# The first steps of a fused adaLN block: conditioning vector and scaling rows as one small tile, a new order on three engines

## Chip, cores and metric

The kernel runs on the eight cores of one Trainium2 chip; each core does the same work on its own 512 tokens, and no data pass between cores. A core has a matrix engine (TensorE, PE in the profile; PEld are its weight loads), a vector engine (VectorE, DVE), ScalarE (ACT), GpSimd (POOL), SyncE (SP), which here only issues transfers, and 16 DMA engines. ScalarE and GpSimd can issue transfers too. Each engine works through its own instructions in program order and waits on semaphores for the others. Times are microseconds (us). The metric is the device time of the slowest core.

## The reference

Cut to what matters (layernorm without weights, exact GELU, two of eight experts per token):

```python
mod = (silu(c) @ wmod).reshape(B, 6, 1, D)           # sa, ca, ga, sb, cb, gb
ga = sign(ga) * maximum(abs(ga), 0.25); gb likewise
h = layernorm(x) * (1 + ca) + sa
scale = h[:, ::S // 4].reshape(B, -1)                # 4 rows of 128: one factor per key
p = softmax((h @ k.T) * scale, axis=-1)              # 512 keys
x = x + ga * (p @ v)
h = layernorm(x) * (1 + cb) + sb
x = x + gb * moe_top2_of_8(h)                        # W1 128x512, exact gelu, W2 512x128 per expert
```

There are 4 batches of 1024 tokens with D = 128; two cores share a batch. The factor of a key comes from the normalised and modulated values of four tokens of the batch, called scaling rows here: 4 rows of 128 values give 512 factors.

## The kernel before

One core holds its 512 tokens as four tiles of 128. The first stage makes the modulation and the keys; then come attention over the four tiles, the second normalisation and gating, and eight experts in turn, each with an up and a down product in two rounded parts. The order of every engine is written out by hand, with a semaphore for each step; no scheduler moves anything.

Inputs of the first stage and their transfers: SyncE issues `first` (line 208), `wm_first` (209, the first two of six modulation matrices), `k` (210), two parts of `late` (211 and 212, the other four modulation matrices, the values, biases), then the eight expert weights (214). ScalarE issues `x`, the tokens (475). `first` is a tile of 128 partitions and 129 columns: columns 0 to 127 hold the four scaling rows, repeated 32 times over the partitions, of which the kernel uses partitions 0 to 3 (`xk_sb`); column 128 is the conditioning vector `c`, one value per partition (`c_col`).

The steps, by engine:

- ScalarE loads the table of the exponential (478), computes exp(-c) from `c_col` (483), later copies the transposed keys out of PSUM (`kraw`, 497) and makes `ht`, the modulated tokens, from transposed ones (501).
- DVE (lines 594 to 662) takes the statistics of the scaling rows (595, 599, 603), with the steps of `sil` = c / (1 + exp(-c)) in between (597, 601, 605), then statistics of token tiles 0 to 2 (609), their aggregates (614), the normalised scaling rows `xkh` (635), an epsilon add for tiles 0 and 1 (619), statistics and aggregates of tile 3 and 2, the copies of the modulation columns `mod` out of PSUM (641, 642), the second epsilon add, the key factors `kfac` (647), the normalised tokens `xh` of tiles 0 and 1 (624), the product `kT` (652) and `xh` of tiles 2 and 3.
- GpSimd makes the identity and takes the reciprocal roots (236 for the scaling rows, 241 for the tokens).
- TensorE runs 9 matmuls on the identity whose results nobody reads (`fill`, 282), the modulation columns (296), the transpose of `xkh` (299), of the keys (286), of `kfac` spread over 128 columns (304), of `xh` (286), four more modulation products on `late` (341, 343), and then the first score matmul (319, `scores(0)`), which waits for `kT` and `ht`. A float32 matmul shows as two passes in the profile.

The opening of TensorE's program in the old form:

```python
pe.wait_ge(s["ident_ready"], 1)
fill(FILL_START, ps_fill)
pe.wait_ge(wm_first_in, 16)
pe.wait_ge(s["sil_ready"], 1)
```

Of the kernel before, what the change touches and what calls it, by code (L numbers as in the profile page):

```python
# [6 lines left out]
ALU = mybir.AluOpType  # L7
ACT = mybir.ActivationFunctionType
# [4 lines left out]
P = 128  # L13
NCORES = 8
EPS = 1e-5


FILL_START, FILL_NORM = 9, 2


def adaln_block(nc, first, x, wm_first, k, late, w, gates, out):
# [8 lines left out]


    _, TT, D = x.shape
    KC = k.shape[1]
    E, _, HW = w.shape
    H = HW // 2
    HC = H // P
    T = KC * P
    GT = TT * P
    C_COL = D
    WM_B = 0  # L40
    V_COL = WM_B + 4 * D
    B1_COL = V_COL + KC * D
# [3 lines left out]
    NL = BR_COL + E  # L46
    SA, CA, SB, CB, GB = range(5)
# [4 lines left out]
    NMSK = 2  # L52
    LOW_POOL = 2
    HI_BY_DMA = 5
    assert D == P and T == GT == H and late.shape[1] == NL and first.shape[1] == C_COL + 1 and HC == TT == KC == 4

    with ExitStack() as ctx:
        def sb(name, shape, dt=F32):
            return ctx.enter_context(nc.sbuf_tensor(name, shape, dt))

        def sem(name):
            return ctx.enter_context(nc.semaphore(name))


        x_sb = sb("x_sb", [P, TT, D])
        first_sb = sb("first_sb", [P, first.shape[1]])
        wm_first_sb = sb("wm_first_sb", [P, 2 * D])
        k_sb = sb("k_sb", [P, KC, D])
        late_sb = sb("late_sb", [P, NL])
# [5 lines left out]
        ident = sb("ident", [P, P])  # L75
# [3 lines left out]
        mod = sb("mod", [P, 5])  # L79
# [3 lines left out]
        kst = sb("kst", [KC, 6])  # L83
        kmv = sb("kmv", [KC, 2])
        krs = sb("krs", [KC, 2])
        xkh = sb("xkh", [KC, D])
# [40 lines left out]
        outT = sb("outT", [P, GT])  # L127

        xk_sb = first_sb[0:KC, 0:D]
        c_col = first_sb[:, C_COL:C_COL + 1]  # L130

        WM_SA, WM_CA = (wm_first_sb[:, i * D:(i + 1) * D] for i in range(2))
        WM_GA, WM_SB, WM_CB, WM_GB = (late_sb[:, WM_B + i * D:WM_B + (i + 1) * D] for i in range(4))
# [7 lines left out]
        ps = [ctx.enter_context(nc.psum_tensor(f"ps{i}", [P, GT], F32)) for i in range(8)]  # L141
        ps_mod, ps_kfac, ps_ga, ps_k = ps[0], ps[1], ps[2], ps[4]
# [11 lines left out]
        NO = len(ps_o)  # L154
        ps_last = (ps_o[(E - 1) % NO], ps_o[E % NO])
        ps_fill, ps_fill2 = ps[5], ps[7]
        ps_kcols = ps[7]

        first_in, x_in, wm_first_in, k_in = map(sem, ("first_in", "x_in", "wm_first_in", "k_in"))
# [2 lines left out]
        gbc_in = [sem(f"gbc_in{e}") for e in range(E)]  # L162
        whi_in = {e: sem(f"whi_in{e}") for e in range(HI_BY_DMA, E)}
        gates_out = sem("gates_out")
        names = """zeroed ident_ready cexp c1 crec sil_ready mod_ps mod_ready mod2_copied mod2_step gb_ready mod2_ready
            ga_ps ga_step ga_ready k_stat k_aggr k_var k_rstd xkh_ready kfac_ps kfac_ready kraw_ps kraw_ready kcols_ps kT_ready
            vg_ready stat1 aggr1 var1 rstd1 xhat1 ht_ps ht_ready scores_ready nmax_ready exp_done pt_ps pt_ready
            av_done rinv_ready x2_done stat2 aggr2 var2 rstd2 xhat2 h2_ps h2_ready h2_hi h2_split x2T_ps
# [3 lines left out]
        s = {n: sem(n) for n in names}  # L172
# [4 lines left out]
        def half(h):  # L177
            return slice(h * HALF, (h + 1) * HALF)
# [25 lines left out]
        with nc.Block() as block:  # L204

            @block.sync
            def _(sp):
                sp.dma_start(first_sb[:, :], first).then_inc(first_in, 16)
                sp.dma_start(wm_first_sb[:, :], wm_first).then_inc(wm_first_in, 16)
                sp.dma_start(k_sb[:, :, :], k).then_inc(k_in, 16)  # L210
                sp.dma_start(late_sb[:, 0:V_COL], late[:, 0:V_COL]).then_inc(wm_in, 16)
                sp.dma_start(late_sb[:, V_COL:NL], late[:, V_COL:NL]).then_inc(late_in, 16)
                for e in range(E):
                    sp.dma_start(wraw[:, e, :], w[e]).then_inc(w_in[e], 16)

                sp.wait_ge(s["gT_ready"], 1)
                sp.dma_start(gates, gT[:, :]).then_inc(gates_out, 16)
                sp.wait_ge(gates_out, 16)
                for e in range(E):
                    sp.dma_start(gbc[:, e, :], gates[e:e + 1, :].to_broadcast([P, GT])).then_inc(gbc_in[e], 16)  # L220
                for i in range(2):
                    sp.wait_ge(s["outT_done"], i + 1)
                    sp.dma_start(out[:, half(i)], outT[:, half(i)]).then_inc(s["out_done"], 16)
                sp.wait_ge(s["out_done"], 32)
# [54 lines left out]
            def _(pe):  # L279
                def fill(n, to):  # L280
                    for _ in range(n):
                        pe.matmul(to[:, 0:P], ident[:, :], ident[:, :], start=True, stop=True)  # L282

                def turn(to, of, tiles=TT):
                    for t in range(tiles):
                        mm = pe.transpose(to[:, tile(t)], of[:, t, :], ident[:, :])  # L286
                    return mm


                pe.wait_ge(s["ident_ready"], 1)  # L290
# [182 lines left out]
            @block.scalar  # L473
            def _(act):
                act.dma_start(x_sb[:, :, :], x).then_inc(x_in, 16)

                def table(func, at):
                    act.activation(warm[:, at:at + 1], mhalf[:, 0:1], func)

                act.wait_ge(s["zeroed"], 1)  # L480
                table(ACT.Exp, 0)
                act.wait_ge(first_in, 16)
                act.activation(sil[:, 0:1], c_col, ACT.Exp, scale=-1.0).then_inc(s["cexp"], 1)


# [7 lines left out]
                    act.activation(whi[:, e, :], wraw[:, e, :], ACT.Copy).then_inc(s["w_hi_act"], 1)  # L493


                act.wait_ge(s["kraw_ps"], 1)
                act.activation(kraw[:, :], ps_k[:, :], ACT.Copy).then_inc(s["kraw_ready"], 1)
                act.wait_ge(s["mod_ready"], 1)
# [93 lines left out]
            def _(dve):  # L592

                dve.wait_ge(first_in, 16)
                dve.bn_stats(kst[:, :], xk_sb).then_inc(s["k_stat"], 1)
                dve.wait_ge(s["cexp"], 1)
                dve.tensor_scalar(sil[:, 1:2], sil[:, 0:1], 1.0, None, ALU.add).then_inc(s["c1"], 1)
                dve.wait_ge(s["k_stat"], 1)
                dve.bn_aggr(kmv[:, :], kst[:, :]).then_inc(s["k_aggr"], 1)
                dve.wait_ge(s["c1"], 1)  # L600
                dve.reciprocal(sil[:, 2:3], sil[:, 1:2]).then_inc(s["crec"], 1)
                dve.wait_ge(s["k_aggr"], 1)
                dve.tensor_scalar(krs[:, 0:1], kmv[:, 1:2], EPS, None, ALU.add).then_inc(s["k_var"], 1)
                dve.wait_ge(s["crec"], 1)
                dve.tensor_tensor(sil[:, 3:4], c_col, sil[:, 2:3], ALU.mult).then_inc(s["sil_ready"], 1)


                def statistics(t):
                    dve.bn_stats(st[:, 0, t, :], x_sb[:, t, :]).then_inc(s["stat1"], 1)

                def variances(h):
                    for t in range(h * HT, (h + 1) * HT):
                        dve.wait_ge(s["stat1"], t + 1)
                        dve.bn_aggr(mv[:, 0, t, :], st[:, 0, t, :]).then_inc(s["aggr1"], 1)

                def add_eps(h):
                    t = slice(h * HT, (h + 1) * HT)
                    dve.wait_ge(s["aggr1"], (h + 1) * HT)
                    dve.tensor_scalar(veps[:, 0, t], mv[:, 0, t, 1], EPS, None, ALU.add).then_inc(s["var1"], 1)

                def normalize(h):
                    dve.wait_ge(s["rstd1"], h + 1)
                    for t in range(h * HT, (h + 1) * HT):
                        op = dve.tensor_scalar(xh[:, 0, t, :], x_sb[:, t, :], mv[:, 0, t, 0:1], rstd[:, 0, t:t + 1],
                                               ALU.subtract, ALU.mult)
                    op.then_inc(s["xhat1"], 1)
# [1 line left out]
                dve.wait_ge(x_in, 16)  # L628
                statistics(0)
                statistics(1)  # L630
                statistics(2)
                variances(0)

                dve.wait_ge(s["k_rstd"], 1)
                dve.tensor_scalar(xkh[:, :], xk_sb, kmv[:, 0:1], krs[:, 1:2], ALU.subtract, ALU.mult).then_inc(s["xkh_ready"], 1)
                add_eps(0)
                statistics(3)
                variances(1)

                dve.wait_ge(s["mod_ps"], 1)  # L640
                dve.tensor_copy(mod[:, SA:SA + 1], ps_mod[:, SA * P:SA * P + 1])
                dve.tensor_scalar(mod[:, CA:CA + 1], ps_mod[:, CA * P:CA * P + 1], 1.0, None, ALU.add).then_inc(s["mod_ready"], 1)
                add_eps(1)

                dve.wait_ge(s["kfac_ps"], 1)
                dve.wait_ge(s["mod_ready"], 1)
                dve.tensor_scalar(kfac[:, :], ps_kfac[:, 0:KC], mod[:, CA:CA + 1], mod[:, SA:SA + 1],
                                  ALU.mult, ALU.add).then_inc(s["kfac_ready"], 1)
                normalize(0)
                dve.wait_ge(s["kraw_ready"], 1)  # L650
                dve.wait_ge(s["kcols_ps"], 1)
# [288 lines left out]
```

## Time and profile before

| what | us |
|---|---|
| median of 2 runs (75.11 to 75.44) | 75.28 |
| the profiled execution | 75.38 |
| its span on the slowest core (72.7 to 73.5 over the cores) | 73.5 |
| TensorE busy | 66.1 (90%) |
| DVE busy | 57.8 (79%) |
| ScalarE busy | 52.1 (71%) |
| GpSimd busy | 13.2 (18%) |

The span runs from the first to the last instruction of a core. Busy shares are averages over the whole span; the change touches only the first stage, about the first 10 us, so the rows below are read from there. Times in rows count from the start of the span of the core named. A row of a timeline has its start, its length, engine, line, operation and, in brackets, how long the engine was idle ahead of it and what ended that.

### The profile page before, as it was taken

To read this page: it belongs to the slowest core of one execution; us is meant where nothing else is said; L and a number is where in the kernel's file an instruction comes from. 1 tells how busy PE (TensorE), PEld (TensorE's weight loads), DVE (VectorE), ACT (ScalarE), POOL (GpSimd) and SP (SyncE) were. 2 spreads that over 40 slices of the span, in tenths; PEclk is the share of its full clock that TensorE was granted. 3 is DMA by queue.
4 is the path that set the end of the run, shared out by engine and by line. 5 is a ranking of instruction groups with operands and counts; after the bars stand their busy time and mean duration, and the time that the engine had idled before them with its cause. 6 is when DMAs were issued, how large, how long until landed. Compare 5 with 4: busy or idle time off the path is not lost.

```text
span 73.5 us, 1447 instructions; the slowest of 8 cores (72.7 to 73.5 us)
## 1 busy us (share of the span) xinstructions
PE 66.1 (90%) x357; PEld 55.2 (75%) x357; DVE 57.8 (79%) x125; ACT 52.1 (71%) x81; POOL 13.2 (18%) x24
## 2 busy tenths in 40 slices
PE   0998789997999998999999999999999999999900
PEld 0997853596989897887888888888888888889900
DVE  0086497987589848979983989979999997999860
ACT  1610326896995998997999996999999996990000
POOL 3033302415364998000000000000000000000000
PEclk9999999999999999999999999999999999999999
DMA  0688999999840001999124889500000000000022
GB/s 0 222 97 243 305 310 310 343 350 285 319 189 16 4 0 27 292 241 267 47 55 109 273 272 256 181 0 0 0 0 0 9 4 0 0 0 0 0 71 72
DMA packets 3911, 9.50 MB, mean 129 GB/s; under 512 B 440, under 2 KB 952, under 8 KB 3904
## 3 DMA queue, kind: packets, MB, share of 16 engines
q1 hardware_dynamic: 3328, 7.58, 34.8%
q0 software_dynamic: 432, 1.57, 8.2%
q10 hardware_dynamic: 144, 0.26, 1.0%
q8 instruction: 3, 0.05, 0.3%
q14 instruction: 4, 0.03, 0.2%
HBM read 9.14 MB, written 0.28 MB: 128 GB/s over the span
## 4 chain that ended last, share of the span: by engine, by line
PE 70%; DVE 8%; DMA 8%; ACT 4%; issue 4%; SPq 1%; DVEq 0%; ACTq 0%
PE ps L431 9%; PE ps L432 9%; PE ps L433 9%; PE ps L385 9%; PE ps L389 8%; PE ps L386 8%; DMA k_sb<-k 8%; PE ps L337 5%; PE ps L319 5%; PE ps L286 4%; DVE splo L770 3%; ACT sphi L549 1%; DVE msk L889 1%; ACT gel L538 1%; DVE kT L652 1%
## 5 line engine op out<-in xcount | busy, mean ns | idle before, releaser
L538 ACT ACTIVATE gel<-ps,late_sb 128x512 f32<-128x512 f32 (+1 forms) x36 | 21.4, 637 | 2.4 <-PE ps L389 2.4
L770 DVE TENSOR_TENSOR splo<-gel,sphi 128x1024 fp32r<-128x1024 f32 x16 | 19.6, 1226 | 3.8 <-ACT sphi L549 3.5
L549 ACT ACTIVATE sphi<-gel 128x1024 fp32r<-128x1024 f32 x14 | 14.8, 1063 | 1.7
L431 PE MATMUL ps<-sphi,wlo 128*128 128x512 f32 (+1 forms) x40 | 14.0, 349 | 0.2 <-DVE splo L770 0.2
L432 PE MATMUL ps<-splo,whi 128*128 128x512 f32 (+1 forms) x40 | 13.9, 348 | 0.0
L433 PE MATMUL ps<-sphi,whi 128*128 128x512 f32 (+1 forms) x40 | 13.9, 346 | 0.0
L385 PE MATMUL ps<-h2hi,wlo 128*128 128x512 f32 (+1 forms) x34 | 12.9, 383 | 0.2 <-ACT gel L538 0.2
L386 PE MATMUL ps<-h2hi,whi 128*128 128x512 f32 (+1 forms) x34 | 12.3, 367 | 0.0
L389 PE MATMUL ps<-h2lo,whi 128*128 128x512 f32 (+1 forms) x34 | 11.7, 372 | 0.0
L431 PEld LDWEIGHTS ps<-sphi,wlo 128*128 128x128 f32 x40 | 7.5, 189 | 1.5 <-issue 0.3
L432 PEld LDWEIGHTS ps<-splo,whi 128*128 128x128 f32 x40 | 7.6, 189 | 1.1
L433 PEld LDWEIGHTS ps<-sphi,whi 128*128 128x128 f32 x40 | 7.6, 189 | 1.0
L802 DVE TENSOR_TENSOR wlo<-wraw,whi 128x512 fp32r<-128x512 f32 x12 | 7.9, 681 | 0.0
L385 PEld LDWEIGHTS ps<-h2hi,wlo 128*128 128x128 f32 x34 | 6.4, 187 | 2.0 <-issue 0.7
L386 PEld LDWEIGHTS ps<-h2hi,whi 128*128 128x128 f32 x34 | 6.4, 188 | 1.1
L389 PEld LDWEIGHTS ps<-h2lo,whi 128*128 128x128 f32 x34 | 5.9, 187 | 1.2
L254 POOL TENSOR_TENSOR wlo<-wraw,whi 128x512 fp32r<-128x512 f32 x4 | 6.1, 1527 | 4.2 <-DVE whi L682 2.2
L282 PE MATMUL ps<-ident 128*128 128x128 f32 x22 | 4.8, 400 | 1.9 <-POOL ident L231 1.9
L282 PEld LDWEIGHTS ps<-ident 128*128 128x128 f32 x22 | 4.4, 305 | 1.9 <-issue 1.9
L778 DVE SCALAR_TENSOR_TENSOR msk<-ps,late_sb,gbc 128x512 f32<-128x512 f32 x7 | 5.2, 745 | 0.0
L337 PE MATMUL ps<-vg,gel 128*128 128x128 f32 x32 | 4.2, 281 | 0.4 <-ACT gel L511 0.4
L319 PE MATMUL ps<-kT,ht 128*128 128x512 f32 x8 | 4.2, 612 | 0.4 <-DVE kT L652 0.4
(109 smaller groups left out, 84.1 us busy)
## 6 DMA issues: line engine op xcount, KB each, us to landing
wraw<-w SPq DMA_DIRECT2D x8, 512.0 KB, 11.4
gbc<-gates SPq DMA_DIRECT2D x8, 256.0 KB, 7.1
whi<-w POOLq DMA_DIRECT2D x3, 512.0 KB, 7.0
late_sb<-late SPq DMA_DIRECT2D x1, 284.0 KB, 6.7
x_sb<-x ACTq DMA_DIRECT2D x1, 256.0 KB, 3.1
k_sb<-k SPq DMA_DIRECT2D x1, 256.0 KB, 5.6
late_sb<-late SPq DMA_DIRECT2D x1, 256.0 KB, 5.9
out<-outT SPq DMA_DIRECT2D x2, 128.0 KB, 1.9
```

The source lines that it names most:

```text
L282: pe.matmul(to[:, 0:P], ident[:, :], ident[:, :], start=True, stop=True)
L319: pe.matmul(ps_s[t][:, :], ht[:, tile(t)], kT[:, :], start=True, stop=True).then_inc(s["scores_ready"], 1)
L385: pe.matmul(ps_u[j][:, c], wlo[:, e, tile(j)], h2hi[:, c], start=True, stop=False)
L386: pe.matmul(ps_u[j][:, c], whi[:, e, tile(j)], h2hi[:, c], start=False, stop=False)
L389: pe.matmul(ps_u[j][:, c], whi[:, e, tile(j)], h2lo[:, c], start=False, stop=True).then_inc(s["u_ready"], 1)
L431: pe.matmul(to[:, c], lo, sphi[:, e % 2, j, c], start=(j == 0), stop=False)
L432: pe.matmul(to[:, c], hi, splo[:, e % 2, j, c], start=False, stop=False)
L433: mm = pe.matmul(to[:, c], hi, sphi[:, e % 2, j, c], start=False, stop=(j == HC - 1))
L538: act.activation(gel[:, e % 2, j, c], (ps_early[j] if e == 1 and j < 2 else ps_u[j])[:, c], ACT.Gelu, bias=b1c[:, n:n + 1]).then_inc(s["ge ...
L549: act.activation(split_part(sphi, e, part), split_part(gel, e, part), ACT.Copy).then_inc(s["sp_hi_act"], 1)
L770: dve.tensor_tensor(split_part(splo, e, part), split_part(gel, e, part), split_part(sphi, e, part).bitcast(F32), ALU.subtract).then_inc(s[ ...
L802: dve.tensor_tensor(wlo[:, e, c], wraw[:, e, c], whi[:, e, c].bitcast(F32), ALU.subtract).then_inc(s["w_lo_dve"], 1)
```

## The change

- `first` becomes a tile of 5 rows and 128 columns: four scaling rows and `c` as a fifth row. TensorE transposes it into PSUM, and `c_col` is now the fifth column there; ScalarE's exponential waits for this transpose (`cT_ps`), not for the transfer.
- The transfer of `k` moves from SyncE's queue to ScalarE's, behind `x`. SyncE issues the `late` parts and the expert weights one place earlier.
- The 9 fills become 2 ahead of the new transpose, 3 behind it, and 2 ahead of the key transposes: 7 in all.
- The two copies of `mod` out of PSUM move from DVE to ScalarE, ahead of `kraw`.
- On DVE the statistics of the scaling rows come in one piece, then `sil`, then `xkh`; the statistics of tiles 0 and 1 with their epsilon add follow; `kfac` comes next, and the statistics of tiles 2 and 3 behind it.

```diff
-FILL_START, FILL_NORM = 9, 2
+FILL_FIRST, FILL_START, FILL_KEYS, FILL_NORM = 2, 3, 2, 2
-        c_col = first_sb[:, C_COL:C_COL + 1]
+        c_col = ps[6][:, KC:KC + 1]
@@ SyncE
                 sp.dma_start(wm_first_sb[:, :], wm_first).then_inc(wm_first_in, 16)
-                sp.dma_start(k_sb[:, :, :], k).then_inc(k_in, 16)
@@ TensorE
                 pe.wait_ge(s["ident_ready"], 1)
+                fill(FILL_FIRST, ps_fill)
+                pe.wait_ge(first_in, 16)
+                pe.transpose(ps[6][:, 0:KC + 1], first_sb[:, :], ident[0:KC + 1, 0:KC + 1]).then_inc(s["cT_ps"], 1)
                 fill(FILL_START, ps_fill)
...
+                fill(FILL_KEYS, ps_fill)
                 pe.wait_ge(k_in, 16)
@@ ScalarE
                 act.dma_start(x_sb[:, :, :], x).then_inc(x_in, 16)
+                act.dma_start(k_sb[:, :, :], k).then_inc(k_in, 16)
...
-                act.wait_ge(first_in, 16)
+                act.wait_ge(s["cT_ps"], 1)
                 act.activation(sil[:, 0:1], c_col, ACT.Exp, scale=-1.0).then_inc(s["cexp"], 1)
...
+                act.wait_ge(s["mod_ps"], 1)
+                act.activation(mod[:, SA:SA + 1], ps_mod[:, SA * P:SA * P + 1], ACT.Copy)
+                act.activation(mod[:, CA:CA + 1], ps_mod[:, CA * P:CA * P + 1], ACT.Copy, bias=1.0).then_inc(s["mod_ready"], 1)
                 act.wait_ge(s["kraw_ps"], 1)
@@ the host's packing
-        first = np.concatenate([np.tile(scaling, (P // len(scaling), 1)), c[b][:, None]], axis=1)
+        first = np.concatenate([scaling, c[b][None]], axis=0)
```

DVE's opening, from the statistics of the tokens on to `kT`, before (`st` and `mv` are statistics and aggregates of the token tiles, `veps` the epsilon add, `xkh` the scaling rows, `mod` the modulation columns):

```order
L609 BN_STATS st<-x_sb 128x6 x3
L614 BN_AGGR mv<-st 128x2 x2
L635 TENSOR_SCALAR xkh<-first_sb,kmv,krs 4x128
L619 TENSOR_SCALAR veps<-mv 128x2
L609 BN_STATS st<-x_sb 128x6
L614 BN_AGGR mv<-st 128x2 x2
L641 COPY mod<-ps 128x1
L642 TENSOR_SCALAR mod<-ps 128x1
L619 TENSOR_SCALAR veps<-mv 128x2
L647 TENSOR_SCALAR kfac<-ps,mod 128x4
L624 TENSOR_SCALAR xh<-x_sb,mv,rstd 128x128 x2
L652 TENSOR_TENSOR kT<-kraw,ps 128x512
```

and the same stretch of DVE in the change:

```order
L613 TENSOR_SCALAR xkh<-first_sb,kmv,krs 4x128
L617 BN_STATS st<-x_sb 128x6 x2
L622 BN_AGGR mv<-st 128x2 x2
L627 TENSOR_SCALAR veps<-mv 128x2
L644 TENSOR_SCALAR kfac<-ps,mod 128x4
L617 BN_STATS st<-x_sb 128x6 x2
L622 BN_AGGR mv<-st 128x2 x2
L627 TENSOR_SCALAR veps<-mv 128x2
L632 TENSOR_SCALAR xh<-x_sb,mv,rstd 128x128 x2
L653 TENSOR_TENSOR kT<-kraw,ps 128x512
```

The copies of `mod` are gone from DVE; two statistics, two aggregates and one epsilon add, which stood ahead of `kfac`, now stand between `kfac` and `xh`.

TensorE's opening in the change (line 280 is the fills, 291 the new transpose, 297 the modulation, 284 the transposes of keys and tokens, 306 that of `kfac`):

```order
L280 MATMUL ps<-ident 128x128 x2
L291 MATMUL ps<-ident,first_sb 128x5
L280 MATMUL ps<-ident 128x128 x3
L297 MATMUL ps<-sil,wm_first_sb 128x128 x2
L300 MATMUL ps<-ident,xkh 128x4
L280 MATMUL ps<-ident 128x128 x2
L284 MATMUL ps<-ident,k_sb 128x128 x4
L306 MATMUL ps<-ident,kfac 128x128 x4
L284 MATMUL ps<-ident,xh 128x128 x2
```

Before, nine fills stood in one piece ahead of the modulation, and nothing between the transposes of `xkh` and of the keys. Behind this stretch the order of every engine is as it was.

## Rows read from the trace of the kernel before

**Rows 1.** Spans of the cores, with the mean granted TensorE clock:

```profile
core 0: 73.0 us, clock 0.991
core 4: 73.5 us, clock 1.000
```

**Rows 2.** The chain that ended last, core 4: start, us, what:

```profile
1.50 0.42 SPq L209
...
1.98 5.63 DMA k_sb<-k
...
7.75 0.64 PE ps L286 x4
...
10.18 1.10 PE ps L319 x2
```

**Rows 3.** Timeline of core 0: start, us, engine, line, operation [idle before]:

```profile
4.68 0.20 ACT L483 ACTIVATE sil<-first_sb 128x1 f32<-128x1 f32 x1 [1.65 <-DMA first_sb<-first]
...
4.99 0.15 DVE L597 TENSOR_SCALAR sil<-sil 128x1 f32<-128x1 f32 x1
...
5.52 0.16 DVE L605 TENSOR_TENSOR sil<-first_sb,sil 128x1 f32<-128x1 f32 x1
...
5.66 0.57 POOL L236 TENSOR_TENSOR krs<-krs,mhalf 4x1 f32<-4x1 f32 x1 [3.87 <-DVE krs L603]
5.79 0.93 PEld L296 LDWEIGHTS ps<-sil,wm_first_sb 128*128 128x128 f32 x4
...
6.67 0.27 DVE L609 BATCH_NORM_STATS2 st<-x_sb 128x6 f32<-128x128 f32 x1
...
7.14 0.16 DVE L641 COPY mod<-ps 128x1 f32<-128x1 f32 x1
...
7.33 0.17 DVE L619 TENSOR_SCALAR veps<-mv 128x2 f32<-128x2 f32 x1
7.51 0.28 DVE L647 TENSOR_SCALAR kfac<-ps,mod 128x4 f32<-128x4 f32 x1
7.71 0.60 DVE L624 TENSOR_SCALAR xh<-x_sb,mv,rstd 128x128 f32<-128x128 f32 x2
...
8.66 0.69 DVE L652 TENSOR_TENSOR kT<-kraw,ps 128x512 f32<-128x512 f32 x1 [0.36 <-PE ps L304]
...
8.96 0.56 ACT L501 ACTIVATE ht<-ps,mod 128x256 f32<-128x256 f32 x1 [0.54 <-PE ps L286]
...
9.67 1.10 PE L319 MATMUL ps<-kT,ht 128*128 128x512 f32 x2
```

**Rows 4.** DMA issues of core 4: count, KB each, us from issue to landing:

```profile
x_sb<-x ACTq DMA_DIRECT2D x1, 256.0 KB, 3.1
k_sb<-k SPq DMA_DIRECT2D x1, 256.0 KB, 5.6
...
wm_first_sb<-wm_first SPq DMA_DIRECT2D x1, 128.0 KB, 3.0
```

**Rows 5.** Waits of SyncE's queue, core 4: us in total, times, longest:

```profile
SPq L218 <- DMA gates<-gT: 1.1, 1, 1.1
```

**Rows 6.** Timeline of core 4, the opening:

```profile
1.06 0.40 ACTq L475 DMA_DIRECT2D x_sb<-x  x1
...
1.55 1.28 ACT L478 ACT_TABLE_LOAD   x1 [1.55 <-POOL ident L229]
...
1.94 4.18 PE L282 MATMUL ps<-ident 128*128 128x128 f32 x18 [1.94 <-POOL ident L231]
...
6.82 0.22 PE L299 MATMUL ps<-ident,xkh 4*128 4x4 f32 x1
```

**Rows 7.** DMA issues of core 3:

```profile
wm_first_sb<-wm_first SPq DMA_DIRECT2D x1, 128.0 KB, 4.2
```

**Rows 8.** DMA issues of core 5:

```profile
wm_first_sb<-wm_first SPq DMA_DIRECT2D x1, 128.0 KB, 3.9
```

**Rows 9.** Timeline of core 6, weight loads of line 296:

```profile
5.58 0.53 PEld L296 LDWEIGHTS ps<-sil,wm_first_sb 128*128 128x128 f32 x4
```

More of the change, by code:

```diff
@@ L38, in adaln_block @@
     GT = TT * P
-    C_COL = D
     WM_B = 0
@@ L54, in adaln_block @@
     HI_BY_DMA = 5
-    assert D == P and T == GT == H and late.shape[1] == NL and first.shape[1] == C_COL + 1 and HC == TT == KC == 4
+    assert D == P and T == GT == H and late.shape[1] == NL and first.shape == (KC + 1, D) and HC == TT == KC == 4
     with ExitStack() as ctx:
@@ L65, in adaln_block @@
         x_sb = sb("x_sb", [P, TT, D])
-        first_sb = sb("first_sb", [P, first.shape[1]])
+        first_sb = sb("first_sb", [KC + 1, D])
         wm_first_sb = sb("wm_first_sb", [P, 2 * D])
@@ L164, in adaln_block @@
         gates_out = sem("gates_out")
-        names = """zeroed ident_ready cexp c1 crec sil_ready mod_ps mod_ready mod2_copied mod2_step gb_ready mod2_ready
+        names = """zeroed ident_ready cexp cT_ps c1 crec sil_ready mod_ps mod_ready mod2_copied mod2_step gb_ready mod2_ready
             ga_ps ga_step ga_ready k_stat k_aggr k_var k_rstd xkh_ready kfac_ps kfac_ready kraw_ps kraw_ready kcols_ps kT_ready
@@ L595, in _ @@
                 dve.bn_stats(kst[:, :], xk_sb).then_inc(s["k_stat"], 1)
+                dve.wait_ge(s["k_stat"], 1)
+                dve.bn_aggr(kmv[:, :], kst[:, :]).then_inc(s["k_aggr"], 1)
+                dve.wait_ge(s["k_aggr"], 1)
+                dve.tensor_scalar(krs[:, 0:1], kmv[:, 1:2], EPS, None, ALU.add).then_inc(s["k_var"], 1)
                 dve.wait_ge(s["cexp"], 1)
                 dve.tensor_scalar(sil[:, 1:2], sil[:, 0:1], 1.0, None, ALU.add).then_inc(s["c1"], 1)
-                dve.wait_ge(s["k_stat"], 1)
-                dve.bn_aggr(kmv[:, :], kst[:, :]).then_inc(s["k_aggr"], 1)
                 dve.wait_ge(s["c1"], 1)
                 dve.reciprocal(sil[:, 2:3], sil[:, 1:2]).then_inc(s["crec"], 1)
-                dve.wait_ge(s["k_aggr"], 1)
-                dve.tensor_scalar(krs[:, 0:1], kmv[:, 1:2], EPS, None, ALU.add).then_inc(s["k_var"], 1)
                 dve.wait_ge(s["crec"], 1)
                 dve.tensor_tensor(sil[:, 3:4], c_col, sil[:, 2:3], ALU.mult).then_inc(s["sil_ready"], 1)
+                dve.wait_ge(s["k_rstd"], 1)
+                dve.tensor_scalar(xkh[:, :], xk_sb, kmv[:, 0:1], krs[:, 1:2], ALU.subtract, ALU.mult).then_inc(s["xkh_ready"], 1)
                 def statistics(t):
@@ L630, in _ @@
                 statistics(1)
-                statistics(2)
                 variances(0)
-                dve.wait_ge(s["k_rstd"], 1)
-                dve.tensor_scalar(xkh[:, :], xk_sb, kmv[:, 0:1], krs[:, 1:2], ALU.subtract, ALU.mult).then_inc(s["xkh_ready"], 1)
                 add_eps(0)
[L637 to L643, printed above, removed]
                 dve.wait_ge(s["kfac_ps"], 1)
@@ L648, in _ @@
                                   ALU.mult, ALU.add).then_inc(s["kfac_ready"], 1)
+                statistics(2)
+                statistics(3)
+                variances(1)
+                add_eps(1)
                 normalize(0)
```

## Prediction

> **What bounds the kernel now.** I began with the spans of the eight cores. The time is that of the slowest core, number 4, with 73.5 us; core 0 needs 73.0 [rows 1]. The execution as a whole took 75.38 us, so 1.9 us lie outside the span. Next I looked for the first instruction that all cores share behind the changed stage: the first score matmul, `scores(0)`, line 319. On core 4 it starts at 10.18 [rows 2], on core 0 at 9.67 [rows 3]. What follows it takes 73.5 - 10.18 = 63.3 us on core 4 and 73.0 - 9.67 = 63.3 us on core 0. So whatever the opening gains or loses at `scores(0)` on the slowest core arrives unchanged at the end, and only the first 10 us matter.
>
> What ends last before `scores(0)` differs by core. On core 4 it is the keys: the chain that ended last runs from the issue of `k_sb` at 1.98 over 5.63 us of transfer to 7.61, then the transposes at 7.75, and by way of the copy `kraw` and the product `kT` to the scores at 10.18 [rows 2], which is landing + 2.57 us. On core 0 the keys are there in time, and the limit is the conditioning chain: `first_sb` lands, ScalarE starts the exponential at 4.68, the vector engine (DVE) finishes `sil` from 5.52, TensorE loads weights for the modulation at 5.79, DVE copies it at 7.14, `kfac` starts at 7.51, the normalisation `xh` at 7.71, ScalarE's `ht`, made from its transpose, at 8.96, the scores at 9.67 [rows 3]. On this core the last thing the scores wait for is `ht`: 8.96 + 0.56 = 9.52. `kT` would be there at 8.66 + 0.69 = 9.35. A gain must therefore shorten both chains, since the slowest of eight cores counts.
>
> **The change part by part.** *The small tile.* `first` shrinks from 64.5 KB to 2.5 KB. It is issued first of all, with `x`, at 1.06 [rows 6], and on core 0 its users start at 4.68 [rows 3]. The trace has no load this small. From below, the last wait for the 16 KB of gates behind their issue is 1.1 us [rows 5], so the landing is not before 2.2; from above, it is not after the present 4.6. I take 3.0, nearer the small transfer. The new transpose then costs a wait, a weight load and a 5-column pass. The like of it, `xkh`, takes 0.22 us [rows 6]. With about 0.1 us of semaphore on either side the exponential could start 0.5 us after the landing, at 3.5.
>
> *The second issue on ScalarE's queue.* The issue of `x` takes 0.40 us, and only then does the table load of 1.28 us start, at 1.55 [rows 6]. The key issue adds 0.45 us ahead of it: the table is loaded at 3.3, the warming call of 0.2 us ends at 3.5, and the exponential starts no earlier than 3.55. This is just as late as the transpose allows, so an earlier landing brings nothing, and one at 3.5 would make it 4.0.
>
> *Until the modulation matmul.* From the exponential to the weight load of line 296 it is 5.79 - 4.68 = 1.11 us [rows 3]; the key statistics, now ahead of it in DVE's order, end some 0.7 us after the landing and fit beside the transpose and the exponential. DVE then waits for the key root on GpSimd, 0.57 us [rows 3], before the statistics of `x` queued behind it; these end near 5.9, still ahead of `kfac` (below). That gives 4.66 for the modulation, against 5.79. The three fills behind the transpose, six passes of 0.21 us (18 in 4.18 us with the last one's tail [rows 6]), end at about the same time, 4.65. But the matmul also needs its weights `wm_first`. They are issued at 1.50 [rows 2] and land 3.0 us later on core 4 [rows 4], 4.2 on core 3 [rows 7] and 3.9 on core 5 [rows 8]: 4.5, 5.7 and 5.4. They lose 64.5 KB of traffic ahead of them. At the 448 KB that `first`, `wm_first` and `x` bring between roughly 2.1 and 4.5, that is 62/448 x 2.4 = 0.35 us, and 0.4 with their small rows; bounds are nothing and 0.6. So the weights come at 4.1 (core 4) to 5.3 (core 3). Taking the second latest, core 5, the modulation starts at 5.0 + 0.15 = 5.15; the floor for all cores is 4.66.
>
> *From there to `kfac`.* The present way is 1.35 us from weight load to the copy by DVE [rows 3]; the chain keeps that (1.30 to 1.35). The two copies move to ScalarE: one more operation of 0.2 us, of which I count 0.13 as its spacing, and 0.31 us from a ScalarE start to a dependent DVE start (4.68 to 4.99 [rows 3]). `kfac` then starts 1.35 + 0.13 + 0.31 = 1.79 us after the weight load: at 6.94 for 5.15, 6.45 for the floor. Today it starts at 7.51 on core 0. So far the change gains 0.6 to 1.0 us.
>
> *What now stands between `kfac` and the scores.* Here most of it is given back. Before, the normalisation followed `kfac` after 0.20 us, since all four statistics were done while DVE waited for the modulation. In the new order two statistics, two aggregates and an epsilon add stand between them. Cost from core 0: `kfac` to the first 0.20, to the second 0.20, from the start of a last statistic to the add 7.33 - 6.67 = 0.66, from the add to the next instruction 0.15, where 7.33 to 7.51 is 0.18 with one wait more [rows 3]. That is 1.21 instead of 0.20, a loss of 1.01 us. Normalisation to scores stays 9.67 - 7.71 = 1.96. The scores now start 1.21 + 1.96 = 3.17 us after `kfac` instead of 2.16. Nothing covers this: DVE works in program order, and TensorE's transpose of `xh`, then `ht`, wait for it. The eight short matmul passes on `late_sb`, which stand on TensorE between the transpose of `xh` and the scores, run beside `ht` as they do now.
>
> *Sum.* Modulation at 5.15 + 1.79 + 3.17 = 10.11, against 10.18: -0.07 us. With the lower ends (spacing 0.10, copies 1.30, add 0.11) it is 9.99: -0.19. With the floor 4.66 it is 9.50 to 9.62: about -0.6. With weights as late as today on core 3, 5.7 + 0.15, it is 10.81: +0.6. I take -0.15 and set it against the profiled execution, 75.38 us, which lies 0.10 above the median 75.28: 75.2 us.
>
> *The keys.* Moved to ScalarE's queue they are issued at 1.50 instead of 1.98, behind `x` alone, and share the engines with `late_sb`, which was behind them before. They landed 5.6 us after their issue on core 4, while `x` with as many bytes took 3.1 [rows 4]. No row ties the slow stretch to a queue. If they land by 7.4 they hide behind the chain above (7.4 + 2.57 = 9.97). The lower bound is 0.5 us gained, 7.1 on core 4; the upper is today's 7.6 or later. A rule of the Trainium skill speaks against this edit: its page DMA: Bandwidth & Descriptors, section Issuing engines are not separate DMA queues, says that transfers of all issuing engines end up interleaved on the same 16 DMA engines, so that a second issuing engine saves only issue time. By that rule core 4's keys come 0.48 us earlier and no more, and its scores at 9.7, ahead of the chain above; by the rows I get the same order, so the sum stands.
>
> **The rivals.** *The gain is whole* (0.15): weights land by 4.5 on every core, the floor holds, `scores(0)` at 9.5 to 9.6, 74.7 us. For it: core 4's weights land at 4.5 even now [rows 4]; against: core 3's at 5.7 [rows 7], and the slowest counts.
>
> *The keys stay last* (0.10): sharing with `late_sb` costs what the earlier issue gives; landing at 7.9 in place of 7.6 makes the scores 10.47 and the time 75.7. It decides from a landing of 7.55 on. For it: 256 KB took 5.6 us [rows 4]; against: `x` shared its stretch with `wm_first` and was quick.
>
> *The clock* (0.17), on the slower side. The granted clock of core 4 reads 1.00 over the span [rows 1], but by its durations TensorE works at the lower of its two levels (1.2 GHz) at first: four weight loads of line 296 take 0.93 us on core 0 [rows 3] and 0.53 on core 6 [rows 9], where 2.4 GHz had come by then. Ahead of the rise TensorE had worked without a break from 1.94 on, 18 passes in 4.18 us [rows 6]. The change puts two waits into this stretch, for `first` near 2.9 and for the weights at up to 5.3. If the rise comes only near 10 us on some core, the ten passes ahead of the scores (`xh` and `late_sb`) take 0.21 instead of half as much each, 1.0 us in all, of which I let 0.3 hide beside `ht`. That is +0.7: 75.9 us. If it stays low through the scores, their eight passes, 1.10 us for two [rows 3], take twice as long, up to 4 us more, partly behind the softmax: 77 us or more. For it: two breaks; against: nine in ten of the stretch remain filled.
>
> **How the numbers follow.** The forecast, 75.2, has 0.58; its own range is 74.9 to 75.5. The whole gain has 0.15, the keys 0.10, the clock 0.17. The range 74.6 to 75.9 takes in all but the longer clock case and the ends. A change of 2%, 1.5 us, is about what a measurement of this kernel can tell from none. Faster than 73.8 would need more than the floor allows: 0.02. Slower than 76.8 needs the long clock case: 0.04. Within: 0.94.
>
> **What would show it.** The exponential near 3.6; line 297's weight load between 4.6 and 5.3 and ended by the weights, not by `sil`; `kfac` 1.8 us behind it; five DVE instructions between `kfac` and `xh`, and 3.1 us from `kfac` to the scores; key landings before 7.4; weight loads of 0.19 or 0.14 us from about 6.7 on. The prediction is wrong if `scores(0)` on the slowest core starts before 9.7 or after 10.6, or if the part behind it is no longer 63.3 us.

## The result and the profile after

| | before | changed |
|---|---|---|
| median, us | 75.29 (10 runs, 75.05 to 76.42) | 77.59 (11 runs, 76.17 to 78.56) |
| ratio | | 1.018 (95%: 1.013 to 1.022) |
| profiled execution, us | 75.38 | 78.19 |
| its span, slowest core (all cores) | 73.5 (72.7 to 73.5) | 76.4 (72.6 to 76.4) |

The changed kernel is slower. Its executions scatter over 2.4 us (the profiled one, 78.19, lies at the slow end), and the ratio counts only those near the fastest; the two medians stand at 77.59/75.29 = 1.031. The prediction was 75.2 us, with a range of 74.6 to 75.9: it missed on the slow side.

The spans of the changed kernel, against [rows 1]:

```profile
core 0: 73.8 us, clock 1.000
...
core 4: 76.4 us, clock 1.000
...
core 7: 72.6 us, clock 1.000
```

The cores have moved apart. Core 7 is faster than any core was before, core 4 is 2.9 us slower than it was. The same program does both, so the two cores together show what the change gains and what it loses. First core 7, the part of its timeline that answers to [rows 3]:

```profile
3.26 1.65 PE L280 MATMUL ps<-ident 128*128 128x128 f32 x6
...
3.43 0.17 ACT L486 ACTIVATE sil<-ps 128x1 f32<-128x1 f32 x1
...
4.58 0.93 PEld L297 LDWEIGHTS ps<-sil,wm_first_sb 128*128 128x128 f32 x4
...
5.88 0.52 PEld L280 LDWEIGHTS ps<-ident 128*128 128x128 f32 x4
...
6.24 0.28 DVE L644 TENSOR_SCALAR kfac<-ps,mod 128x4 f32<-128x4 f32 x1 [0.61 <-ACT mod L501]
6.33 0.47 PEld L284 LDWEIGHTS ps<-ident,k_sb 128*128 128x128 f32 x4
...
7.41 0.60 DVE L632 TENSOR_SCALAR xh<-x_sb,mv,rstd 128x128 f32<-128x128 f32 x2
...
9.35 0.30 PEld L321 LDWEIGHTS ps<-kT,ht 128*128 128x128 f32 x2
9.38 1.10 PE L321 MATMUL ps<-kT,ht 128*128 128x512 f32 x2
```

Here the weights were in time, and the modulation's weight loads follow the fills without a gap. They still take 0.93 us for four, the fills behind them 0.52, and the key transposes 0.47: TensorE came up to its higher level (2.4 GHz) at about 5.7. The scores start at 9.38, and 72.6 - 9.38 = 63.2 us follow.

The same stretch on core 4:

```profile
3.25 1.65 PE L280 MATMUL ps<-ident 128*128 128x128 f32 x6
...
3.44 0.15 ACT L486 ACTIVATE sil<-ps 128x1 f32<-128x1 f32 x1
...
5.55 1.20 PE L297 MATMUL ps<-sil,wm_first_sb 128*128 128x128 f32 x4 [0.65 <-DMA wm_first_sb<-wm_first]
...
7.19 0.28 DVE L644 TENSOR_SCALAR kfac<-ps,mod 128x4 f32<-128x4 f32 x1 [1.40 <-ACT mod L501]
...
7.68 0.87 PEld L284 LDWEIGHTS ps<-ident,k_sb 128*128 128x128 f32 x4
...
8.36 0.60 DVE L632 TENSOR_SCALAR xh<-x_sb,mv,rstd 128x128 f32<-128x128 f32 x2
...
9.91 0.69 DVE L653 TENSOR_TENSOR kT<-kraw,ps 128x512 f32<-128x512 f32 x1 [0.94 <-PE ps L306]
...
10.33 0.57 ACT L507 ACTIVATE ht<-ps,mod 128x256 f32<-128x256 f32 x1 [0.69 <-PE ps L284]
...
11.52 0.55 PEld L321 LDWEIGHTS ps<-kT,ht 128*128 128x128 f32 x2
11.59 2.05 PE L321 MATMUL ps<-kT,ht 128*128 128x512 f32 x2
```

The fills end at 4.90, the weights come later, and TensorE waits 0.65 us. From then on everything has the durations of the lower level (1.2 GHz): 0.87 us for four key transposes where core 7 needs 0.47, and 2.05 for two score passes where it needs 1.10. The first weight load of the scores at the short duration starts at 15.28.

The chain that ended last on core 4 shows what the low level does to the order of things:

```profile
1.48 3.83 DMA wm_first_sb<-wm_first
...
5.55 1.20 PE ps L297 x4
...
6.94 1.15 PE ps L280 x4
8.10 0.85 PE ps L284 x4
8.95 0.85 PE ps L306 x4
9.80 0.43 PE ps L284 x2
10.23 0.43 PE ps L343 x2
10.66 1.07 PE ps L345 x6
11.73 1.06 PE ps L321
```

Before, this chain ran through the transfer of the keys [rows 2]. Now TensorE itself is the bound from the modulation to the scores: 22 passes, the four of the two new fills first, start between 6.88 and 11.59, one every 4.71/22 = 0.214 us, without a gap. `kT` (9.91 + 0.69) and `ht` (10.33 + 0.57) are both ready by 10.90, 0.7 us before the scores, so DVE's order no longer decides here. On core 7 it is `ht` at 8.67 + 0.56 = 9.23 that the scores await.

The account of core 4: from the modulation (5.52, its first weight load) to the scores it takes 6.07 us, on core 7 4.80: 1.27 us lost to the low level. Behind the start of the scores core 4 takes 76.4 - 11.59 = 64.8 us, core 7 63.2: another 1.6. Together 2.9 us, which is the whole rise of core 4's span from 73.5 to 76.4. With core 7's two stretches the same core would have come to 5.52 + 4.80 + 63.2 = 73.5, an estimate; that this is its time of before is chance, since before it waited for its keys.

Over the eight cores, the first weight load of short duration starts at 5.73 on core 7, between 9.07 and 11.30 on cores 0, 2, 3 and 5, and at about 15 on cores 1, 4 and 6. The last three have spans of 76.1 to 76.4, the others 72.6 to 74.7. Before, it started by 7.7 on all eight. The scatter of the times goes with this: in 7 of 12 executions of the change at least one core needed 75.4 us or more, as these three do.

### The profile page after: what moved, and what is told of

The parts are those of the page before. It is cut to its first block, busy times and chain, and to the rows that moved or that the text cites. A ratio compares the mean times of both kernels' runs of the same rounds, so it can differ in the third digit from the quotient of the medians.

```text
span 76.4 us, 1442 instructions; the slowest of 8 cores (72.6 to 76.4 us)
## 1 busy us (share of the span) xinstructions
PE 69.3 (91%) x354; PEld 57.3 (75%) x354; DVE 58.0 (76%) x123; ACT 51.8 (68%) x83; POOL 13.2 (17%) x24
## 4 chain that ended last, share of the span: by engine, by line
PE 84%; DMA 5%; ACT 2%; issue 2%; DVE 2%; SPq 0%; DVEq 0%; ACTq 0%
PE ps L387 10%; PE ps L433 10%; PE ps L391 9%; PE ps L434 9%; PE ps L435 9%; PE ps L388 9%; PE ps L321 7%; PE ps L339 5%; DMA wm_first_sb<-wm_first 5%; PE ps L284 4%; PE ps L280 2%; PE ps L297 2%; PE ps L345 1%; DVE msk L890 1%; PE ps L306 1%
## 5 line engine op out<-in xcount | busy, mean ns | idle before, releaser
L321 PE MATMUL ps<-kT,ht 128*128 128x512 f32 x8 | 5.5, 803 | 0.0
L280 PEld LDWEIGHTS ps<-ident 128*128 128x128 f32 x18 | 3.7, 294 | 1.9 <-issue 1.9
## 6 DMA issues: line engine op xcount, KB each, us to landing
wraw<-w SPq DMA_DIRECT2D x8, 512.0 KB, 11.3
```

Source lines behind the costliest of these rows:

```text
L321: pe.matmul(ps_s[t][:, :], ht[:, tile(t)], kT[:, :], start=True, stop=True).then_inc(s["scores_ready"], 1)
```

## The experiments

The four runs e9 to e12 were made on a chip where every kernel, that of before too, needed 64 to 65 us behind its scores; only their openings and medians are read.

**Two theories.** *The clock:* the two pauses of TensorE keep it at the lower level past the start of the scores; fills without a pause bring the time back even though they come later. *The order:* `xh` comes 1 us later behind the statistics, and the clock only adds scatter.

**e1, the pause filled.** Seven fills instead of three between the new transpose and the modulation.

```diff
-FILL_FIRST, FILL_START, FILL_KEYS, FILL_NORM = 2, 3, 2, 2
+FILL_FIRST, FILL_START, FILL_KEYS, FILL_NORM = 2, 7, 2, 2
```

> The change with 2, 7 and 2 fills in place of 2, 3 and 2, nothing else. Clock theory (the breaks between the fills and the modulation keep TensorE at 1.2 GHz on most cores): without the break the weight loads fall to 0.19 and 0.14 us by 7.5 on every core, as before the change, although the modulation starts only near 6.3; kfac near 7.8, first scores near 11.0, 63.2 us behind them, 76.1 us, so about 1.5 us less than the change. Rival (the loss is the later xh in DVE's order and late weights, the clock is only a companion): the modulation is later by 0.6 us on the slowest core, so the time grows to 78.

Measured: 76.54 us (76.21 to 76.90), 1.016 (1.010 to 1.021). The span of the slowest core fell from 76.4 to 75.1. Core 3 in its timeline:

```profile
6.35 0.97 PEld L297 LDWEIGHTS ps<-sil,wm_first_sb 128*128 128x128 f32 x4
...
8.38 0.47 PEld L284 LDWEIGHTS ps<-ident,k_sb 128*128 128x128 f32 x4
...
11.20 1.10 PE L321 MATMUL ps<-kT,ht 128*128 128x512 f32 x2
```

The modulation starts over 1 us later than on core 3 of the change (5.21), and yet the key transposes run at the higher level, and all cores take 63.2 to 63.5 us behind their scores. Four fills more took the median from 77.59 to 76.54, as the clock theory had it; the rise came later than its 7.5, though, at 7.9 to 8.6 on cores 1 to 3 and at 9.72 on core 7, where TensorE had waited 0.72 us for `first`. What the fills took away are the executions with a core at 75.4 us or more: none of four has one. The ratio, 1.016 against 1.018, hardly moved, since the fills themselves hold the modulation back.

**e2, the pause alone.** The kernel of before, with fewer fills ahead of the modulation and two ahead of the key transposes. Nothing else of the change is in it.

```diff
-FILL_START, FILL_NORM = 9, 2
+FILL_START, FILL_KEYS, FILL_NORM = 5, 2, 2
@@ TensorE
+                fill(FILL_KEYS, ps_fill)
                 pe.wait_ge(k_in, 16)
```

> The kernel before with its 9 fills turned into 5 ahead of the modulation and 2 ahead of the key transposes: only the fills change, as many as the change has. Clock theory: TensorE pauses from 4.1 to the modulation at 5.6 to 6.0, stays at 1.2 GHz to 10 us or more on most cores, and on some through the scores; first scores at 10.5 to 11.5, 77 to 78 us. Rival (fills are idle work off the path): 75.3, or a little less.

Measured: 78.84 us (78.39 to 79.08), 1.045 (1.038 to 1.052). The fills alone cost more than the whole change. Core 0:

```profile
6.01 1.20 PE L296 MATMUL ps<-sil,wm_first_sb 128*128 128x128 f32 x4 [1.60 <-DVE sil L606]
...
12.04 2.05 PE L320 MATMUL ps<-kT,ht 128*128 128x512 f32 x2
```

TensorE waits 1.60 us for `sil` where it had been filled without a break [rows 6]. The scores come at 12.04 instead of 9.67 [rows 3] and at 2.05 us for two passes instead of 1.10. Over the cores the rise came between 9.0 and 16.0.

**e3, the old order of DVE.** In the change, the statistics of tiles 2 and 3 go back ahead of `kfac`.

```diff
                 add_eps(0)
+                statistics(2)
+                statistics(3)
+                variances(1)
+                add_eps(1)
...
                                   ALU.mult, ALU.add).then_inc(s["kfac_ready"], 1)
-                statistics(2)
-                statistics(3)
-                variances(1)
-                add_eps(1)
                 normalize(0)
```

> The change with the statistics of tiles 2 and 3 and their epsilon add put back ahead of kfac on DVE, nothing else. Theory (two losses that add up, clock and order): the clock stays late as in the change, xh follows kfac after 0.2 us instead of 1.2, kfac itself is up to 0.3 us later, so the scores come 0.7 to 0.9 us earlier: 76.8 us. Rival (the order costs nothing, since at 1.2 GHz TensorE's own passes ahead of the scores end last): within 0.2 us of the change, 77.5.

Measured: 78.06 us (77.66 to 78.49), 1.036 (1.028 to 1.044): no gain over the change, and all four executions have a core at 75.9 us or more. The two kinds of core tell why. Core 6 (72.0 us):

```profile
6.78 0.59 DVE L632 TENSOR_SCALAR xh<-x_sb,mv,rstd 128x128 f32<-128x128 f32 x2
...
8.87 1.10 PE L321 MATMUL ps<-kT,ht 128*128 128x512 f32 x2 [0.15 <-issue]
```

and core 3 (76.7 us) of the same execution:

```profile
7.51 0.60 DVE L632 TENSOR_SCALAR xh<-x_sb,mv,rstd 128x128 f32<-128x128 f32 x2
7.80 0.87 PEld L284 LDWEIGHTS ps<-ident,k_sb 128*128 128x128 f32 x4
...
11.71 2.05 PE L321 MATMUL ps<-kT,ht 128*128 128x512 f32 x2
```

Where the clock is up, `xh` follows `kfac` after 0.20 us and the scores start at 8.87; six cores ended at 72.0 to 73.7. Where it stays low (cores 3 and 7), `xh` follows just as soon (7.51 behind 7.31 on core 3), and the scores still come at 11.71: 18 passes from 7.80 at 0.214 us are 3.85, to 11.65. At the lower level the order costs nothing, and the slowest core has the lower level.

**e4, both.**

```diff
-FILL_FIRST, FILL_START, FILL_KEYS, FILL_NORM = 2, 3, 2, 2
+FILL_FIRST, FILL_START, FILL_KEYS, FILL_NORM = 2, 7, 2, 2
@@ DVE: the four calls ahead of kfac, as in e3
```

> The change with both edits: 2, 7 and 2 fills, and the old DVE order. Theory of two losses: clock up by 7.5 on all cores, modulation near 6.3, kfac 7.8, xh 8.0, first scores 10.0, 75.2 us, within noise of the kernel before. Rival (transposed tile and keys on ScalarE's queue cost something by themselves): 76 or more.

Measured: 75.99 us (75.62 to 76.70), 1.010 (1.007 to 1.014). Better than either alone: beside e3 only the fills differ, and 78.06 us became 75.99. But it is 0.6 us above the 75.39 of before, where I had expected 75.2. Its slowest core, core 0 (74.0 us), shows the next term:

```profile
7.59 1.01 PE L280 MATMUL ps<-ident 128*128 128x128 f32 x4
...
8.33 0.48 PEld L284 LDWEIGHTS ps<-ident,k_sb 128*128 128x128 f32 x4
...
9.90 0.69 DVE L653 TENSOR_TENSOR kT<-kraw,ps 128x512 f32<-128x512 f32 x1 [1.21 <-ACT kraw L503]
10.84 1.10 PE L321 MATMUL ps<-kT,ht 128*128 128x512 f32 x2 [0.36 <-DVE kT L653]
```

On this core the keys had landed at 5.2 (issued at 1.46, 3.7 us to landing). They wait for the modulation, as always, and then for the two new fills from 7.59 on. `kT` is the last thing the scores wait for, and the fills ahead of the key transposes made it late.

**e5, e6: no fills ahead of the keys, and the keys' queue.** e5 is e3 with fills 2, 6, 0; e6 is e5 with the keys back on SyncE's queue.

```diff
-FILL_FIRST, FILL_START, FILL_KEYS, FILL_NORM = 2, 3, 2, 2
+FILL_FIRST, FILL_START, FILL_KEYS, FILL_NORM = 2, 6, 0, 2
@@ e6 only
+                sp.dma_start(k_sb[:, :, :], k).then_inc(k_in, 16)
-                act.dma_start(k_sb[:, :, :], k).then_inc(k_in, 16)
```

> The change with 2, 6 and 0 fills and the old DVE order. Theory (two losses, clock and order, and the two fills ahead of the key transposes a third: they held TensorE 0.4 to 0.9 us behind landed keys in the run with 2, 7 and 2 fills): modulation near 5.8, clock up by 7.5 on nearly all cores, key transposes from 6.6 to 7.2, kT near 8.5, first scores 9.5 to 9.9, 74.8 to 75.1 us, a little under the kernel before. Rival (something else in the small tile or the key issue costs): still at 75.8 to 76.

> The run with 2, 6 and 0 fills and the old DVE order, with the key transfer back on SyncE's queue behind the modulation weights. If the move of the keys helps: some cores get the keys at 7.2 to 7.6, first scores there 9.8 to 10.2, 0.2 to 0.4 us more than its pair, 75.3 us. If it does nothing but save issue time that is hidden: the same as its pair within 0.2 us.

Measured: e5 75.32 us (12 runs), 1.002 (0.999 to 1.005); e6 75.23 us (12 runs), 1.0002 (0.998 to 1.0025). With unbroken fills, none ahead of the keys, and the old order, the change is level with the kernel of before. The queue of the keys makes no difference that can be measured.

**e7, the new order alone.** The kernel of before with the four calls of e3 moved the other way, behind `kfac`.

```diff
-                statistics(2)
                 variances(0)
...
-                statistics(3)
-                variances(1)
...
-                add_eps(1)
...
                                   ALU.mult, ALU.add).then_inc(s["kfac_ready"], 1)
+                statistics(2)
+                statistics(3)
+                variances(1)
+                add_eps(1)
```

> The kernel before with one edit on DVE: the statistics of tiles 2 and 3 and their epsilon add stand behind kfac. At the high clock the order's price shows alone. My step (xh 1.2 us behind kfac instead of 0.2): first scores at 10.4 to 10.8 on the cores that wait for the modulation, 63.3 us behind them, 75.9 to 76.2 us. Rival (hidden behind the keys): 75.3 us.

Measured: 75.75 us (75.54 to 76.61), 1.008 (1.005 to 1.012). Core 0:

```profile
7.24 0.28 DVE L643 TENSOR_SCALAR kfac<-ps,mod 128x4 f32<-128x4 f32 x1
...
8.41 0.60 DVE L624 TENSOR_SCALAR xh<-x_sb,mv,rstd 128x128 f32<-128x128 f32 x2
...
10.38 1.10 PE L319 MATMUL ps<-kT,ht 128*128 128x512 f32 x2
```

`xh` stands 1.17 us behind `kfac` instead of 0.20 [rows 3], and the scores come at 10.38 instead of 9.67. The order costs some 0.5 us of the whole, where the clock is up. One core shows that fills alone do not secure the clock: core 3 worked through 9 fills and the modulation, then waited 1.01 us for its keys, and its rise came at 11.37.

**e8, the small tile alone.** The kernel of before with the tile of 5 rows, its transpose, and fills 2 and 6 around it.

```diff
-FILL_START, FILL_NORM = 9, 2
+FILL_FIRST, FILL_START, FILL_NORM = 2, 6, 2
-        c_col = first_sb[:, C_COL:C_COL + 1]
+        c_col = ps[6][:, KC:KC + 1]
@@ the transpose and its waits as in the change
```

> The kernel before with the small transposed tile alone and 2 and 6 fills around its transpose; keys on SyncE's queue, copies of the modulation on DVE and DVE's order as before. The exponential starts near 3.5 instead of 3.9 to 4.9, the modulation still near 5.8 because of the fills and the weights, DVE's statistics end earlier, so kfac at 7.1 to 7.3 instead of 7.3 to 7.7 and first scores 0.2 us earlier where the keys are in time: 75.0 to 75.3 us. Rival (the transfer of 64.5 KB held back keys and weights): 74.7.

Measured: 75.35 us (74.84 to 75.75), 1.0015 (0.999 to 1.004). The exponential starts at 3.42 to 4.09 instead of 3.88 to 4.88, and nothing measurable comes of it. e5 shows where it goes; its core 0:

```profile
3.44 0.15 ACT L486 ACTIVATE sil<-ps 128x1 f32<-128x1 f32 x1
...
5.77 0.97 PEld L297 LDWEIGHTS ps<-sil,wm_first_sb 128*128 128x128 f32 x4
...
7.48 0.28 DVE L648 TENSOR_SCALAR kfac<-ps,mod 128x4 f32<-128x4 f32 x1 [0.90 <-ACT mod L501]
```

The exponential is 1.24 us earlier than in [rows 3], but the fills that TensorE needs without a break end at 5.77, and the modulation starts there: 5.79 before. An earlier `sil` could only be used with fewer fills, which e12 and e14 try below without a gain.

**e9, e13: the whole change with fills 2, 6, 0.** New order, small tile, keys on ScalarE's queue; only the fills differ from the change. e13 repeats e9 on another chip.

```diff
-FILL_FIRST, FILL_START, FILL_KEYS, FILL_NORM = 2, 3, 2, 2
+FILL_FIRST, FILL_START, FILL_KEYS, FILL_NORM = 2, 6, 0, 2
```

> The whole change with 2, 6 and 0 fills in place of 2, 3 and 2; DVE's new order and the keys on ScalarE's queue stay. If clock and order are the whole account: clock up by 7.1 to 8.0, modulation 5.8, xh 1.2 us behind kfac near 8.6, first scores 10.5 to 10.7, 75.8 us, as far above the kernel before as the new order alone (+0.5). Rival (a further cost hides in the change): 76.3 or more.

> The whole change with 2, 6 and 0 fills, timed beside the kernel before on another chip. If clock and order are the whole account: 0.4 to 0.7 us above before, ratio 1.006 to 1.010, with first scores at 10.4 to 11.0 on the slowest core and 63.2 us behind them. Rival (a further cost): ratio 1.013 or more.

Measured: e9 77.85 us beside 77.13 of the kernel before; e13 75.92 us (75.88 to 76.24), 1.010 (1.0065 to 1.0133). Core 7 of e13:

```profile
5.99 0.93 PEld L297 LDWEIGHTS ps<-sil,wm_first_sb 128*128 128x128 f32 x4
...
8.72 0.60 DVE L632 TENSOR_SCALAR xh<-x_sb,mv,rstd 128x128 f32<-128x128 f32 x2
10.69 1.10 PE L321 MATMUL ps<-kT,ht 128*128 128x512 f32 x2
```

The clock is up by 8.9 on every core, all cores take 63.2 to 63.4 us behind their scores, and what remains, 1.010, is what the order costs by itself, 1.008 in e7, within the intervals.

**e10 to e12, e14: how many fills.** e10 is the kernel of before with its 9 fills and two more ahead of the keys. e11, e12 and e14 are e6 with fewer fills.

```diff
@@ e10, in the kernel of before
+FILL_START, FILL_KEYS, FILL_NORM = 9, 2, 2
@@ e11 and e14, in e6
+FILL_FIRST, FILL_START, FILL_KEYS, FILL_NORM = 2, 5, 0, 2
@@ e12, in e6
+FILL_FIRST, FILL_START, FILL_KEYS, FILL_NORM = 2, 4, 0, 2
```

> The kernel before with 2 more fills ahead of the key transposes, 9 and 2. They stand in the way of keys that have landed: 0.43 us at the high clock and up to 0.85 at the low one; on the cores whose keys land late they cost nothing. First scores near 10.0 to 10.3, 75.4 to 75.7 us. Rival (fills are free): 75.25.

> The pair with keys on SyncE and the old DVE order, with one fill less ahead of the modulation: 2, 5 and 0. Where the weights are there by 5.3 the modulation starts at 5.35 instead of 5.77, first scores 9.2 to 9.4 on most cores, 74.9 us, the best of all. Risk: TensorE pauses on the cores with late weights, the clock comes later there, and the slowest core loses more than the others gain: 75.6 or more.

> The same with 2, 4 and 0 fills: fills end near 5.0, modulation 4.95 to 5.5. By the clock theory the pauses now reach most cores, the clock rises late on several, first scores 9.0 on the best and 10.5 to 11.5 on the worst: 76 to 77.5 us. If short pauses do no harm: 74.6.

> 2, 5 and 0 fills, old DVE order, keys on SyncE, on another chip. If the clock comes up by 7.9 on all cores in nearly all executions: first scores 9.3 to 9.7, ratio 0.994 to 0.998. If the shorter fill stretch loses the clock in a share of executions: two groups of times, one at 74.8 and one 1 to 3 us above, ratio about 1 or more.

Measured: beside 77.13 us of the kernel before, e10 77.19, e11 77.07 (76.37 to 79.75, in two groups), e12 78.71 (76.61 to 79.32). e14, e11 on another chip, 75.17 us, 1.000 (0.997 to 1.003). Two fills ahead of the keys cost nothing measurable in e10, whose 9 unbroken fills let its scores start at 9.7 to 10.0; in e4 they showed on the slowest core. With one fill less than e6 nothing is gained. With two less the scores start at 9.0 to 10.75, with the rise as late as 10.39 on two cores; e12 stands 1.6 us above the kernel of before, but with a scatter of 2.7 us it is inconclusive as a time. No version was faster than the kernel of before by more than its interval.

The runs in a row, each nearer to the kernel of before (`ratio` as in the result, `quotient` that of the medians):

| kernel | fills | DVE's order | median, us | kernel before beside it | quotient | ratio |
|---|---|---|---|---|---|---|
| the change | 2, 3, 2 | new | 77.59 | 75.29 | 1.031 | 1.018 |
| e1 | 2, 7, 2 | new | 76.54 | 75.39 | 1.015 | 1.016 |
| e13 | 2, 6, 0 | new | 75.92 | 75.20 | 1.010 | 1.010 |
| e5 | 2, 6, 0 | old | 75.32 | 75.23 | 1.001 | 1.002 |
| e6, keys on SyncE | 2, 6, 0 | old | 75.23 | 75.23 | 1.000 | 1.000 |

So by the medians about half of the change's loss goes with the pause ahead of the modulation, and the rest in about equal parts with the two fills ahead of the keys (and one of the other fills, not told apart) and with DVE's order. By the ratio the first step is next to nothing: what the pause costs is above all the executions in which a core stays low past the scores. Counted over all executions, 12 of 96 cores needed 75.4 us or more in the change, 8 of 32 in e2 and 5 of 32 in e3; in the runs with eight fills or more ahead of the modulation (e1, e4 to e8, e13) it was 2 of 472, in e14 with seven 1 of 96, and in the kernel of before beside them 9 of 496.

## Why the prediction was wrong

**The step that failed** is the choice of the likeliest case: that TensorE would be at its higher level by about 6.7, as before. I had the rival, *the clock*, with its mechanism, two breaks among the fills, but gave it 0.17 and set against it that most of the stretch remains filled. That argument fell: in the change a wait of 0.65 us (core 4) or 0.28 (core 1, 5.19) was followed by the lower level until about 15. e2 shows the cause by itself, at 1.045 with nothing but the fills changed, and e10, with 9 and 2, that it is not the two fills ahead of the keys. The Trainium skill, page TensorE: Matmul & The Clock Gate, section HAM oscillation — how this bites in real kernels, tells of a kernel whose waits for transfers between bursts of matmuls bring TensorE back to the lower clock. What the runs here show is a near case and not the same: TensorE had not yet risen when it waited 0.65 us on core 4, and its rise came at 15.28.

**The rival's price** was near, but by another path. For a rise near 10 I had ten passes ahead of the scores at the lower level, 0.7 us after what hides beside `ht`. It was 22 passes, since the fills, the key transposes and those of `kfac` run low too and form one queue with them; on cores 0, 2 and 5, whose rise came between 10.0 and 11.3, the way from the modulation to the scores took 5.50 to 5.83 us instead of core 7's 4.80, 0.7 to 1.0 more. The longer form of the rival, "77 us or more", is what happened on three cores, and the slowest counts: 1.27 us ahead of the scores and 1.6 behind them on core 4. To a time above 76.8 I had given 0.04.

**The weights.** I let `wm_first` land 0.4 us earlier for the 64.5 KB less ahead of it, and took the modulation at 5.15 on the core that decides. It landed 2.9 to 4.0 us after its issue, as against 2.9 to 4.2 before; the modulation started between 4.58 and 5.74. Over the eight cores the mean was 3.55 us and is 3.53: the lower bound that I had named, nothing, was the right one. And no run had an early modulation and an early rise together on all cores: in e13, with the clock up by 8.9, the fills hold the modulation to 5.76 and later, `kfac` starts at 7.5 on most cores, as before, and the loss by DVE's order stands alone, 75.92 us.

**Two fills at no cost.** I did not price the fills ahead of the key transposes. On core 0 the keys landed at 1.47 + 5.1 = 6.6, and the key transposes started at 7.08, behind the fills. At the lower level those four passes add 0.85 us to TensorE's queue, and in e4 they hold landed keys back too.

**What held.** The exponential started at 3.42 to 3.55 (3.55 predicted), bounded by the table load. From the modulation's weight load to `kfac` it is 1.66 us (1.79). `kfac` to `xh` is 1.17 us (1.21, from 0.20), and e7 shows this order alone at 1.008, so the loss of the moved statistics was real and near its size. `xh` to the scores is 1.97 (1.96), on core 7 alone; core 4 needs 3.23 at the lower level. The 63.3 us behind the scores held on the five cores whose clock rose by 11.3, and not on the other three (64.8 to 65.0). The keys landed by 7.3 and were not the last thing on any core, and e5 and e6, which differ in the keys' queue alone, stand at 1.002 and 1.0002 with intervals that overlap. The Trainium skill, DMA: Bandwidth & Descriptors, Issuing engines are not separate DMA queues, has it that a second issuing engine saves only issue time; these two runs agree.

**What stays open.** Which cores stay low for longest is not explained: core 5 waited 0.87 us ahead of its modulation and rose at 10.25, core 1 waited 0.28 and rose at 15.20, and on core 6 the modulation followed the fills almost at once (4.96 behind 4.91) and the rise came at 15.12. With eight fills or more, too, single cores rose late after a wait elsewhere: core 3 of e7 behind its keys (above), core 1 of e8 at 9.74 after 0.41 us of waiting for `first`. The runs show that fewer fills make late rises frequent and more fills make them rare, not what decides on one core.

## What to carry to other kernels

- Matmuls that nobody reads can be load-bearing: before they are cut, look at the first short weight load behind them on every core, and price the work that would run at the lower level, with all that is queued behind it on TensorE.
- An earlier operand is worth nothing while the engine that uses it must stay busy with something else until a later point; here 1.24 us of earlier `sil` came to 0.02 us.
- When a stage runs at half its rate, its bound changes: DVE's order, worth 0.5 us at one level, was worth nothing at the other. Such a part shows its price only once the clock has been put right: e3 gained nothing over the change, e5 over e13 0.8%.

## What the runs showed of the hardware

The granted clock in the records does not show the level at which TensorE runs. On core 4 of the change, by stretches (us, busy time and count of each engine, clock, DMA share, GB/s):

```profile
6.00:12.00 6.00, 6.00 (x28) 5.76 (x28) 3.03 (x12) 1.40 (x4) 1.33 (x2) 1.00 0.99 290
...
16.00:76.00 60.00, 55.90 (x309) 46.98 (x307) 50.85 (x93) 47.63 (x73) 9.65 (x11) 1.00 0.30 91
```

It reads 1.00 in both, though two score weights load in 0.55 us in the first and in 0.30 on core 7 at the same place. The Trainium skill, TensorE: Matmul & The Clock Gate, section Seeing it yourself, warns that the profile's records of the clock gate's changes have been seen to be unreliable on trn2; the 1.00 of this trace agrees. Here the durations of one shape, at two places, tell the level.

A load of 2.5 KB in 5 rows, issued first of all at 1.06, was used by DVE from 2.57 to 3.18 over the eight cores of the change, 1.5 to 2.1 us later, and on core 7 of e1 from 3.82 only. Taking 62 KB out of the way of the 128 KB behind it did not bring these earlier by more than the cores differ among themselves (2.9 to 4.0 us to landing against 2.9 to 4.2).
